# Row loads of a two-network graph kernel: one transfer of 128 partitions in place of one of 112 and one of 13

**Trace summary.** One profiled execution on the slowest core, in us unless ns is written; L12 is line 12 of the kernel. 1 busy time (PEld: TensorE's weight loads), 2 busy tenths in 40 slices (PEclk: granted clock), 3 DMA queues, 4 the chain that ended last, 5 costly groups with the idle time before them and its releaser, 6 DMA issues. The chain is left out here.

```text
span 2223.6 us, 31317 instructions
## 1 busy us (share of the span) xinstructions
PE 1956.3 (88%) x7584; PEld 1108.2 (50%) x7584; DVE 1628.2 (73%) x3468; ACT 1311.9 (59%) x2509; POOL 1217.9 (55%) x944
## 2 busy tenths in 40 slices
PE   3899999989999698998598697899999999599997
PEld 2444444444333344444233243667777777355554
DVE  6799999967699799999334587777766775455553
ACT  3688888852212577777333211877777776466662
POOL 7466556418850333333588233645555555688874
PEclk9899999999699899999798899799999999799999
DMA  6888888744221799999544146999999996754431
GB/s 177 251 260 258 257 252 256 242 145 93 52 52 38 269 358 373 365 379 358 172 124 115 50 139 180 270 317 307 318 308 306 306 322 211 182 125 122 127 103 26
DMA packets 285897, 476.10 MB, mean 214 GB/s; under 512 B 82181, under 2 KB 158866, under 8 KB 285593
## 3 DMA queue, kind: packets, MB, share of 16 engines
q1 hardware_dynamic: 235494, 440.94, 62.8%
q0 software_dynamic: 46400, 33.03, 7.3%
q10 hardware_dynamic: 3824, 0.13, 0.1%
HBM read 272.01 MB, written 202.55 MB: 213 GB/s over the span
## 5 line engine op out<-in xcount | busy, mean ns | idle before, releaser
L390 POOL DMA_INDIRECT first_x<-in_x,first_index x200 | 261.5, 1308 | 158.7 <-ACT first_xn L584 82.2
L1019 POOL TENSOR_TENSOR last_xh<-hd 125x512 f32<-125x512 f32 x100 | 127.6, 1277 | 211.9 <-DMA hd<-in_x 198.3
L785 POOL DMA_INDIRECT second_entry<-node_map,second_si x100 | 129.2, 1292 | 198.1 <-DVE src_row L800 172.9
L1103 PE MATMUL last_psH<-last_g,W2a 128*128 128x500 f32 x400 | 191.2, 601 | 26.4 <-DVE last_hid L1065 26.0
L1112 PE MATMUL last_psO<-W2b,last_hid 128*125 128x128 f32 x1600 | 191.2, 273 | 0.0
L1112 PEld LDWEIGHTS last_psO<-W2b,last_hid 128*125 128x125 f32 x1600 | 182.8, 188 | 0.9 <-issue 0.9
L203 ACT ACTIVATE last_xn<-last_x,last_nb,last_rstd 125x128 f32<-125x128 f32 x400 | 164.0, 487 | 0.7 <-DVE last_nb L1059 0.7
L544 PE MATMUL first_psW<-first_h,W_in 128*128 128x500 f32 x300 | 153.5, 594 | 0.0
L1154 POOL DMA_INDIRECT out<-elast_o,elast_ends x100 | 127.0, 1270 | 47.4 <-issue 45.6
L1146 POOL DMA_INDIRECT att_rows<-h_rows,src_row x100 | 129.9, 1299 | 30.6 <-issue 29.0
L1154 POOL DMA_INDIRECT node_map<-att_er,att_idx x100 | 126.5, 1265 | 33.8 <-issue 29.6
(11 more groups left out here) (288 smaller groups left out, 5104.7 us busy)
## 6 DMA issues: line engine op xcount, KB each, us to landing
hT<-first_h SPq DMA_DIRECT2D x100, 250.0 KB, 3.3
yT<-first_y SPq DMA_DIRECT2D x100, 250.0 KB, 3.8
yT<-second_y SPq DMA_DIRECT2D x50, 500.0 KB
hd<-yT SPq DMA_DIRECT2D x50, 500.0 KB
first_x<-in_x SPq DMA_DIRECT2D x100, 224.0 KB
h_rows<-second_rows SPq DMA_DIRECT2D x50, 448.0 KB
hd<-h_rows SPq DMA_DIRECT2D x50, 448.0 KB
hd<-in_x SPq DMA_DIRECT2D x50, 448.0 KB
```

The lines of the kernel that those rows point to most:

```text
L390: pool.indirect_dma_start(x[:, to % X, j], None, a["x"], bass.IndirectOffsetOnAxis(index[:, end, r % 2, j:j + 1], 0), bounds_check=last_no ...
L785: pool.indirect_dma_start(entry[:, q], None, scratch.node_map, bass.IndirectOffsetOnAxis(si[:, q], 0), bounds_check=last_node, oob_is_err= ...
L1019: pool.tensor_tensor(xh[:, q % 4], xin(q), hin(q), ALU.add).then_inc(m.xh, 1)
L1103: last = pe.matmul(psH[h][:, 0:CH], w.W2a[:, 0, h * 128:(h + 1) * 128], g[:, q % 2], start=True, stop=True)
```

**Timings so far.**

| | before |
|---|---|
| time, median of 3 runs | 2225.4 us (2223.12 to 2228.34) |
| the profiled execution's own time, and its span | 2225.41 us, 2223.6 us |
| busy in the span: TensorE, VectorE, ScalarE, GpSimd | 88%, 73%, 59%, 55% |
| moved by DMA | 476.10 MB, mean 214 GB/s |
| hardware queue of SyncE (q1) | 235494 packets, 440.94 MB, 62.8% of 16 engines |

**Computes.**

```python
h = jnp.maximum(_layernorm(x, axis=-1), 0.0)
x = x + _L0_gnn_ref(h, edge_index, edge_weight1, ...)   # two layers of attention over edges, gate, batch norm
h = jnp.maximum(_layernorm(x, axis=-1), 0.0)
x = x + _L1_gnn_ref(h, edge_index, edge_attr_128, u, batch0, ...)
...
    # _L1_gnn_ref
    h = jnp.concatenate([x[row], edge_attr], axis=1)
    h = jax.nn.relu(h @ W1a + b1a) @ W1b + b1b
    s = jax.ops.segment_sum(h, col, num_segments=x.shape[0])
    cnt = ...
    agg = s / jnp.maximum(cnt, 1.0)[:, None]
    h2 = jnp.concatenate([x, agg, u[batch]], axis=1)
    return jax.nn.relu(h2 @ W2a + b2a) @ W2b + b2b
```

**Patch.** A new function load_rows issues one transfer of 128 partitions for each row load, where move_rows issued two. The three partitions more take the 12 rows of the table that follow the chunk, and nothing reads them; their buffers are made 128 partitions high. Where the table ends before those rows, one transfer of 125 partitions is made. The waits count the completions of one transfer in place of two. Stores of rows stay as they were. Hunks that only change a buffer's height, a slice or a count in the same way are left out where "..." stands.

```diff
@@ -150,6 +150,16 @@
     eng.dma_start(out[SPLIT:TILE], in_[SPLIT:TILE]).then_inc(sem, n)
 
 
+def load_rows(eng, buf, table, row0, sem, n=1):
+
+    if row0 + n * CH + (128 - TILE) * TILES > table.shape[0]:
+        rows = table[bass.ds(row0, n * CH), :].rearrange("(c p j) f -> p c (j f)", c=n, j=TILES)
+        eng.dma_start(buf[0:TILE], rows if n > 1 else rows[:, 0]).then_inc(sem, 16)
+        return
+    steps_of = [[TILES * D, 128], [CH * D, n], [1, TILES * D]]
+    eng.dma_start(buf, bass.AP(table.tensor, table.offset + row0 * D, steps_of if n > 1 else steps_of[0::2])).then_inc(sem, 16)
+
+
 def flat(buf, q):
     return buf[:, q].rearrange("p j f -> p (j f)")
 
...
@@ -227,7 +237,8 @@
     rounds = chunks // U
     with phase(nc, "first", (early.written, early.flagged)) as ph:
         index = ph.sb("index", [TILE, 2, 2, TILES], I32)
-        x = ph.sb("x", [TILE, X, TILES, D])
+        xin = ph.sb("x", [128, X, TILES, D])
+        x = xin[0:TILE]
         xn = ph.sb("xn", [TILE, 2, TILES, D])
         st = ph.sb("st", [TILE, 2, U * TILES, 3])
         rstd, nb = (ph.sb(n, [TILE, 2, U * TILES]) for n in ("rstd", "nb"))
...
@@ -255,7 +266,7 @@
         names = "stats rstd nb xn xn2 xT h0 w_in h1 xz sig y ystats ywn"
         m = Group(**{n: ph.stage(n + "_made") for n in names.split()})
         root_step = ph.count("root_step")
-        x_full = lambda k: 32 if k % U < DST else 16 * TILES
+        x_full = lambda k: 16 if k % U < DST else 16 * TILES
 
         def chunk(k):
 
...
@@ -282,7 +293,7 @@
                     if k % U < DST:
                         hold(sp, ph.seen, m.xn, made(k - X))
                         hold(sp, ph.seen, m.xn2, made(k - X))
-                        move_rows(sp, flat(x, k % X), rows_of(a["x"], chunk(k)), x_loaded[k % X])
+                        load_rows(sp, flat(xin, k % X), a["x"], chunk(k), x_loaded[k % X])
 
                 def load_index(k):
                     r, end = k // U, k % U - DST
...
@@ -872,7 +883,7 @@
 
     at = q * (2 * CH + 4 * TILES * D)
     words = hd.rearrange("p c e -> p (c e)")
-    rows = lambda n: words[0:TILE, at + 2 * CH + n * 2 * TILES * D:at + 2 * CH + (n + 1) * 2 * TILES * D].rearrange("p (c f) -> p c f", c=2)
+    rows = lambda n: words[:, at + 2 * CH + n * 2 * TILES * D:at + 2 * CH + (n + 1) * 2 * TILES * D].rearrange("p (c f) -> p c f", c=2)
     return words[:, at:at + 2 * CH], rows(0), rows(1)
 
 
...
@@ -880,8 +891,8 @@
     q = t % len(ready.last_y)
     yin, hin, xin = last_pair(hd, q)
     sp.dma_start(yin, cols_of(scratch.yT, t * 2 * CH, 2 * CH)).then_inc(ready.last_y[q], 16)
-    move_rows(sp, hin, pair_rows(scratch.h2, t * 2 * CH), ready.last_x[q])
-    move_rows(sp, xin, pair_rows(a["x"], t * 2 * CH), ready.last_x[q])
+    load_rows(sp, hin, scratch.h2, t * 2 * CH, ready.last_x[q], 2)
+    load_rows(sp, xin, a["x"], t * 2 * CH, ready.last_x[q], 2)
 
 
 def dense_last(nc, a, w, scratch, out, ahead, hd, ready):
...
@@ -892,7 +903,7 @@
     U = 8
     with phase(nc, "last", ready.last_y + ready.last_x) as ph:
         yin = lambda s: last_pair(hd, s // 2)[0][:, s % 2 * CH:(s % 2 + 1) * CH]
-        hin, xin = (lambda s, n=n: last_pair(hd, s // 2)[n][:, s % 2].rearrange("p (j f) -> p j f", j=TILES) for n in (1, 2))
+        hin, xin = (lambda s, n=n: last_pair(hd, s // 2)[n][0:TILE, s % 2].rearrange("p (j f) -> p j f", j=TILES) for n in (1, 2))
         xh = ph.sb("xh", [TILE, 4, TILES, D])
         act1 = ph.sb("act1", [128, 2, CH])
         x1 = ph.sb("x1", [TILE, U, TILES, D])
...
@@ -958,7 +969,7 @@
                     hold(sp, ph.seen, e.rows, made(c - 2))
                     sp.dma_start(eyn[:, s], cols_of(scratch.ydT, e_col(c))).then_inc(e_loaded[s], 16)
                     sp.dma_start(ehd[:, s], cols_of(scratch.hdT, e_col(c))).then_inc(e_loaded[s], 16)
-                    move_rows(sp, flat(exd, s), rows_of(scratch.xd, e_col(c)), e_loaded[s])
+                    load_rows(sp, flat(exd, s), scratch.xd, e_col(c), e_loaded[s])
 
                 def store_edges(c, s, r):
                     hold(sp, ph.seen, e.rows, made(c))
...
@@ -968,7 +979,7 @@
                 for s in range(2):
                     sp.wait_ge(e_stored[s], 16 + 32 * len(range(s, ECHUNK, 2)))
                 for k in range(AHEAD_CHUNKS):
-                    move_rows(sp, ahead.x[:, k, 0:TILES].rearrange("p j f -> p (j f)"), rows_of(scratch.x1, NODES + k * CH), ahead.x_loaded[k])
+                    load_rows(sp, ahead.x[:, k, 0:TILES].rearrange("p j f -> p (j f)"), scratch.x1, NODES + k * CH, ahead.x_loaded[k])
                 for q in range(U // 2):
                     for sems in (x1_stored, x1_stored2, o_stored, o_stored2):
                         sp.wait_ge(sems[q], 16 + 16 * len(range(q, NCHUNK // 2, U // 2)))
...
@@ -1003,7 +1014,7 @@
                     act.activation(hid[:, q % 4, 0], psH[0][:, 0:CH], ACT.Relu, bias=w.b2u[:, 0:1]).then_inc(m.hid0, 1)
 
                 def edges_bn(c, s, r):
-                    act.wait_ge(e_loaded[s], 64 * r + 64)
+                    act.wait_ge(e_loaded[s], 48 * r + 48)
                     act.wait_ge(e.h3, made(c - 2))
                     act.activation(eact[:, s], eyn[:, s], ACT.Relu, bias=w.bn[:, 1:2], scale=w.bn_neg[:]).then_inc(e.bn, 1)
 
...
@@ -1079,7 +1090,7 @@
                 def edges_rows(c, s, r):
                     dve.wait_ge(e.turned, made(c))
                     dve.wait_ge(e_stored[s], 32 * r + 16)
-                    dve.tensor_tensor(flat(erows, s), psE[0:TILE], flat(exd, s), ALU.add).then_inc(e.rows, 1)
+                    dve.tensor_tensor(flat(erows, s), psE[0:TILE], flat(exd, s)[0:TILE], ALU.add).then_inc(e.rows, 1)
 
                 unrolled(NCHUNK, U, [(4, edges(edges_h3)), (6, edges(edges_rows)), (9, make_hid1), (4, bias), (2, make_x1), (11, make_o), (2, stats)])
 
...
@@ -1601,17 +1612,18 @@
     U, X = 4, 2 * AHEAD_CHUNKS
     N2 = 2 * TILES
     with phase(nc, "elast", ahead.x_loaded + ahead.moved) as ph:
-        x2 = ph.sb("x2", [TILE, AHEAD_CHUNKS, N2, D])
+        x2 = ph.sb("x2", [128, AHEAD_CHUNKS, N2, D])
         x_loaded, moved = (a + ph.loaded(n, AHEAD_CHUNKS) for a, n in (
             (ahead.x_loaded, "x_loaded"), (ahead.moved, "moved")))
 
         def of(first, second, k):
 
             return (first if k % X < AHEAD_CHUNKS else second)[:, k % AHEAD_CHUNKS]
-        x_of = lambda k: of(ahead.x, x2, k)
+        xin_of = lambda k: of(ahead.x, x2, k)
+        x_of = lambda k: xin_of(k)[0:TILE]
         ends = ph.sb("ends", [TILE, U, TILES], I32)
         xb = ph.sb("xb", [TILE, U, TILES, D])
-        ea = ph.sb("ea", [TILE, U, TILES, D])
+        ea = ph.sb("ea", [128, U, TILES, D])
         xn = ph.sb("xn", [TILE, 2, N2, D])
         st = ph.sb("st", [TILE, U, N2, 3])
         sd = ph.sb("sd", [TILE, U, N2])
...
@@ -1642,11 +1654,11 @@
                         return
                     hold(sp, ph.seen, m.xb, made(k - X))
                     hold(sp, ph.seen, m.xn, made(k - X))
-                    move_rows(sp, x_of(k)[:, 0:TILES].rearrange("p j f -> p (j f)"), rows_of(scratch.x1, NODES + k * CH), x_loaded[k % X])
+                    load_rows(sp, xin_of(k)[:, 0:TILES].rearrange("p j f -> p (j f)"), scratch.x1, NODES + k * CH, x_loaded[k % X])
 
                 def load_attr(k, q, r):
                     hold(sp, ph.seen, m.eaT, made(k - U))
-                    move_rows(sp, flat(ea, q), rows_of(a["edge_attr_128"], k * CH), ea_loaded[q])
+                    load_rows(sp, flat(ea, q), a["edge_attr_128"], k * CH, ea_loaded[q])
 
                 def load_run(k, q, r):
                     hold(sp, ph.seen, m.mean, made(k - U))
...
@@ -1687,7 +1699,7 @@
 
                 def stats(k, q, r):
                     dve.wait_ge(moved[k % X], per * (k // X) + per)
-                    dve.wait_ge(x_loaded[k % X], 32 * (k // X) + 32)
+                    dve.wait_ge(x_loaded[k % X], 16 * (k // X) + 16)
                     dve.wait_ge(m.nb, made(k - U))
                     pair_stats(dve, x_of(k), st[:, q], m.stats)
 
...
@@ -1761,10 +1773,10 @@
                     last.then_inc(m.o_ps, 1)
 
                 def turn_attr(k, q, r):
-                    pe.wait_ge(ea_loaded[q], 32 * r + 32)
+                    pe.wait_ge(ea_loaded[q], 16 * r + 16)
                     pe.wait_ge(m.g, made(k))
                     for j in range(TILES):
-                        last = pe.transpose(psT[0][:, j * TILE:(j + 1) * TILE], ea[:, q, j], w.ident[0:TILE, 0:TILE])
+                        last = pe.transpose(psT[0][:, j * TILE:(j + 1) * TILE], ea[0:TILE, q, j], w.ident[0:TILE, 0:TILE])
                     last.then_inc(m.eaT, 1)
 
                 def hidden(k, q, r):
...
@@ -1874,7 +1886,7 @@
         with ExitStack() as both:
             outer = lambda n, s, d=F32: both.enter_context(nc.sbuf_tensor("ahead_" + n, s, d))
             sems = lambda n: [nc.alloc_semaphore(f"ahead_{n}{q}") for q in range(AHEAD_CHUNKS)]
```

(8 more changed lines are left out.)

**Predicted.** TensorE was taken as nearly the bound, with transfers a second bound in the last dense stage. 10 us gained there (40% of a 25 us cap) and at most 1 or 2 us in the first stage gave 2214 us, range 2200 to 2229.

**Outcome.** New time over old: 0.9843, so faster.

| | before | after |
|---|---|---|
| time, median of 4 runs | 2225.99 us (2223.12 to 2228.34) | 2189.46 us (2187.99 to 2192.43) |
| ratio after / before | | 0.9843, 95% interval 0.9805 to 0.988 |
| span of the profiled execution | 2223.6 us | 2186.2 us |
| SyncE's queue | 235494 packets, 440.94 MB | 232971 packets, 443.20 MB |

The kernel is 36.5 us (1.6%) faster. From the page after: TensorE, DMA share and rate in 40 slices.

What follows compares the result with a forecast made beforehand.

Steps and rivals of the forecast that it cites:

- TensorE and the transfers bound the last dense stage together: Last dense stage, about 1400 to 1850 us: TensorE busy 47.27 of 50 us, transfers a second bound at DMA share 1.05.
- TensorE's idle time caps the gain at 25 us: Last dense stage: TensorE's idle time, 2.7 of 50 us, caps the gain at 5.5% of 450 us, 25 us.
- 40% of the cap, 10 us: Last dense stage: the gain taken is 40% of the 25 us that TensorE's idle time allows, 10 us.
- The long issues of the short transfers are back pressure, handed on in part to the transfer behind: Last dense stage's load queue: short transfers' 813 and 1104 ns are issue (425 and 432 at least) plus back pressure, partly handed on.
- 0.9% more traffic may cost up to 4 us: Last dense stage: 3 of 125 rows added, 0.9% of the traffic, cost up to 4 us if only DMA engines pace it.
- At most 1 or 2 us in the first stage: First stage, where buffers run far ahead: a gain of at most 1 or 2 us.
- The way to the other side: Last dense stage limited by bytes alone: extra rows cost 0.9% of 450 us, fewer completions give nothing; 2230 us.

**Why the prediction had the direction right and the size wrong.**

The kernel went from 2226.0 to 2189.5 us (ratio 0.9843, interval 0.9805 to 0.988). The forecast was 2214 us, with 2200 as the low end, so the change was forecast as about a third of what it is.

**The main cause of the gain.** Row loads of 112 partitions slowed the DMA traffic of the last dense stage; loads of whole 128 partitions don't. The stage was bound by its transfers at 311 GB/s: from 1450 to 1750 us the engines' share was 1.04, the load queue waited for nothing, GpSimd waited 137.7 us for rows, and a packet took 106 ns in the mean. With whole transfers the same queue moves 344 GB/s at 93 ns a packet, the loads run ahead of the compute, and TensorE is busy for 300 of 300 us where it was busy for 280.84. The stage became 34.7 us shorter (511.2 to 476.5), which is the gain. With only the pair loads put back to 112 and 13 partitions the kernel took 2218.0 us, 0.9986 of the kernel before beside it, so by this they carry most of it; by its one traced execution it is half, 17.2 us of the stage, and the single edge load was not put back alone. Two runs show that the number of transfers has no part that can be seen: with each pair load issued as two transfers of 128 partitions, one a chunk, the kernel took 2188.2 us, and with whole loads and an extra 13-partition transfer behind each it took 2191.0. A third shows that the partitions covered decide: as two transfers of 64 partitions, with the same count, bytes and pieces, it took 2239.9 us. That it was the 112-partition transfer is shown by elimination alone; a short one that always lands on partitions 112 to 124 was not tried beside whole loads. Why such a transfer is slow is not visible in a trace, as packets are not shown by engine or by port. The Trainium skill, page SBUF — State Buffer, section Door 1: The DMA port swizzle, gives sixteen ports, each serving two groups of four partitions, and its page DMA: Bandwidth & Descriptors, section The descriptor swizzle, says that a transfer of 128 partitions gives each engine one of these ports. It may be inferred that 112 partitions, if they go seven to an engine, are not whole groups of four, so that several engines meet at a port. A mean packet of 106 ns in place of 93 would fit that, and no run shows it.

**"TensorE and the transfers bound the last dense stage together": held.** GpSimd's 193.0 us of waiting for rows are gone, TensorE's 25.4 us behind VectorE fell to 1.3, and the load queue now waits for compute, 135.2 us.

**"TensorE's idle time caps the gain at 25 us": too small, a mis-sized term.** It was scaled from one stretch of 50 us in which TensorE was busy for 47.27; the stretches around it, from 1450 to 1850 us, have 45.14 to 48.15. From the first to the last of the stage's ScalarE steps on hd, before and after:

```profile
1394.00:1857.00 463.00, 431.96 (x2654) 334.84 (x2655) 337.42 (x714) 357.36 (x785) 248.46 (x194) 0.97 1.03 307
```
```profile
1388.00:1816.00 428.00, 421.91 (x2653) 331.01 (x2654) 319.00 (x712) 356.77 (x785) 242.15 (x193) 0.98 0.96 335
```

TensorE was idle for 31.0 us and is now idle for 6.1: 24.9 us of the gain. The other 10.1 us are busy time that it no longer needs for the same matmuls, a piece that the cap left out. About half of it is the granted clock, as the psH matmuls from 1450 to 1750 us show. Before:

```profile
L1103 PE MATMUL last_psH<-last_g,W2a x240: 582/582/1127, 1452.0 to 1746.8; 128*128 128x500 f32 x120
```
```profile
L1103 PE MATMUL last_psH<-last_g,W2a 128*128 128x500 f32 x240 | 115.8, 606 | 19.2 <-DVE last_hid L1065 19.2
```

and after:

```profile
L1114 PE MATMUL last_psH<-last_g,W2a x268: 582/582/585, 1449.8 to 1749.0; 128*128 128x500 f32 x134
```
```profile
L1114 PE MATMUL last_psH<-last_g,W2a 128*128 128x500 f32 x268 | 123.4, 583 | 0.0
```

Most take 582 ns in both. Before, where TensorE had waits in between, the clock fell to the lower of its two levels (1.2 in place of 2.4 GHz) now and then, 0.98 in the mean, and a matmul took up to 1127 ns; after, with TensorE busy without a gap, it stayed at 1.00. The mean of 606 ns against 583 is 5.5 us over 240 matmuls. Where the rest of the 10.1 us went is open.

**"40% of the cap, 10 us": the step that failed.** It came from weighing issues saved against bytes added, as if the engines' rate were fixed. That the change could alter what a packet costs was not considered. The rate rose from 311 to 344 GB/s and could go further (359 with the extra short transfers), so the transfers ceased to be a bound, and the stage gave 34.7 us in place of 10: nearly all that TensorE's idle time and clock left. The direction came out right for another reason than the one given: the forecast's gain was to come from fewer issues and completions, and with most of these put back the time did not change.

**The long issues of the short transfers are back pressure, handed on in part to the transfer behind: right as far as the rows show.** The whole loads now take 463 and 493 ns to issue, where the short transfers took 813 and 1104. The column load of yT, issued ahead of them, rose from 345 to 843 ns in the middle case. The short store of x1, the same in both kernels, fell from 1107 to 434. Before:

```profile
L882 SPq DMA_DIRECT2D hd<-yT x47: 337/345/1424, 1382.8 to 1833.7; - x47
```
```profile
L949 SPq DMA_DIRECT2D x_rows<-last_x x42: 432/1107/1764, 1400.5 to 1799.0; - x42
```

and after:

```profile
L893 SPq DMA_DIRECT2D hd<-yT x47: 326/843/1467, 1377.2 to 1782.5; - x47
```
```profile
L960 SPq DMA_DIRECT2D x_rows<-last_x x45: 320/434/1189, 1403.9 to 1797.5; - x45
```

So a part moved to another issue, and a part went away with the slow packets.

**"0.9% more traffic may cost up to 4 us": it cost nothing measurable.** The traffic rose from 440.94 to 443.20 MB, and even the extra short transfers, 3.3% more for a pair of chunks, left the stage at 475.9 us, against 476.5.

**"At most 1 or 2 us in the first stage": held in the stretch looked at.** From 280 to 430 us TensorE is busy for 142.13 us before and 141.97 after, both at 257 GB/s and a share of 0.84. Over all that lies ahead of the last dense stage, executions differ by more than 2 us.

**The way to the other side, a stage limited by bytes alone and 2230 us, did not come.** It too held the rate fixed.

**What to carry to other kernels.**

Where a stage waits for its transfers and the load queue waits for nothing, do not take the rate as given: compare the mean time of a packet between two forms before counting issues or bytes. Here it fell from 106 to 93 ns and the rate rose by a tenth, while the whole kernel's traffic grew by 0.5%. A share of the DMA engines near 1 does not tell whether they are the limit; the load queue's own waits do. In a stage like this give a load all 128 partitions, even when three of them bring rows that nothing reads; 112 and 13 cost 1.6% of this kernel. When the room for a gain is taken from TensorE's idle time, take it over the whole stage, and add the matmuls that ran at the lower clock.

**What the runs showed that was not expected.**

- 125 partitions in one transfer instead of 128 cost 270 us for the 100 pair loads of h2 and x (2459.0 us in one execution, against 2189.5 us), with the engines busy for only 66%. The Trainium skill, page DMA: Bandwidth & Descriptors, section on why a DMA increments its semaphore by 16, has the number of engines as the largest divisor of the slowest dimension up to 16, so 5 for 125; the estimate made from it before the run, 2400 to 2550 us, held.
- Small transfers cost no time that could be measured where the load queue had time to spare: 92 more of 52 KB (two for each of 46 pairs) left the time within the spread (2191.0 us), as the queue rose to 359 GB/s and waited 61.0 us of 300 for VectorE instead of 78.4.
- VectorE's sum of the edge columns, which reads nothing that the row loads bring, took 1100 ns in the middle case from 1450 to 1750 us before and 680 after. Why it was drawn out is open. The rows before, and after:

```profile
L1077 DVE TENSOR_TENSOR last_eh<-last_eact,last_ehd x15: 683/1100/1826, 1463.8 to 1743.8; 128x500 f32<-128x500 f32 x15
```
```profile
L1088 DVE TENSOR_TENSOR last_eh<-last_eact,last_ehd x17: 678/680/1023, 1456.0 to 1745.3; 128x500 f32<-128x500 f32 x17
```
